# The normalisation of both layer norms on GpSimd instead of VectorE

**Profile.** One profiled execution on the slowest core, in us unless ns is written; L12 is line 12 of the kernel. 1 busy time (PEld: TensorE's weight loads), 2 busy tenths in 40 slices (PEclk: granted clock), 3 DMA queues, 4 the chain that ended last, 5 costly groups with the idle time before them and its releaser, 6 DMA issues.

```text
span 746.2 us, 13200 instructions; the slowest of 8 cores (739.1 to 746.2 us)
## 1 busy us (share of the span) xinstructions
PE 518.6 (69%) x4443; PEld 271.3 (36%) x4443; DVE 636.8 (85%) x751; ACT 652.1 (87%) x651; POOL 178.3 (24%) x141
## 2 busy tenths in 40 slices
PE   1497643687538586459875788757786878797896
PEld 1244321333204232234434344334443444455452
DVE  5688899999999999889999999999999988966351
ACT  2599999999999999999999999999999999973331
POOL 3154202311110055120230353111221151221033
PEclk9789875799757979787999789978999899998999
DMA  8969991810100048720000185311620070008001
GB/s 233 154 112 168 176 194 35 206 50 15 43 1 1 1 103 199 176 60 1 1 29 1 27 244 155 85 58 58 156 71 30 2 197 30 31 32 210 14 37 76
DMA packets 58020, 64.77 MB, mean 87 GB/s; under 512 B 36307, under 2 KB 37731, under 8 KB 57956
## 3 DMA queue, kind: packets, MB, share of 16 engines
q1 hardware_dynamic: 48932, 44.45, 22.8%
q0 software_dynamic: 8208, 19.14, 13.0%
q10 hardware_dynamic: 816, 0.34, 0.2%
HBM read 56.72 MB, written 17.96 MB: 100 GB/s over the span
## 4 chain that ended last, share of the span: by engine, by line
DVE 30%; ACT 20%; issue 18%; PE 15%; DMA 10%; POOL 4%; DVEq 1%; SPq 1%; POOLq 0%; ACTq 0%
ACT s_ring L1072 12%; DVE s_ring L831 11%; ACT s_ring L1067 5%; PE ps_q L1305 3%; DMA s_e<-Ebuf 3%; PE ps_q L1317 3%; DVE s_xk L937 3%; DVE s_bst L769 3%; DMA s_wval<-W_val 2%; DMA Ebuf<-s_w 2%; DVE s_mx L858 2%; POOL s_w L656 2%; PE ps_x L1235 2%; PE ps_q L1169 2%; PE ps_q L1286 2%
## 5 line engine op out<-in xcount | busy, mean ns | idle before, releaser
L831 DVE TENSOR_TENSOR s_ring<-s_D 128x4096 bf16<-128x4096 bf16 (+2 forms) x128 | 299.9, 2346 | 3.6 <-ACT s_bd L1026 2.0
L1072 ACT ACTIVATE s_ring<-s_ring,s_pcols 128x512 bf16<-128x512 bf16 (+1 forms) x378 | 291.2, 860 | 4.0 <-DVE s_ring L831 4.0
L1067 ACT ACTIVATE s_ring<-s_ring,s_bdmgc 128x4096 bf16<-128x4096 bf16 x64 | 232.1, 3655 | 5.5 <-DVE s_ring L831 5.4
L1235 PE MATMUL ps_x<-s_ring,s_bd 128*32 128x256 bf16 (+1 forms) x1512 | 93.3, 352 | 118.7 <-ACT s_ring L1067 56.0
L662 POOL TENSOR_TENSOR s_rs<-s_ve,s_mhalf 128x1 f32<-128x1 f32 (+2 forms) x34 | 54.8, 1612 | 374.8 <-DVE s_ve L774 374.8
L1235 PEld LDWEIGHTS ps_x<-s_ring,s_bd 128*32 128x32 bf16 x1512 | 33.5, 100 | 163.7 <-issue 161.9
L1305 PE MATMUL ps_q<-s_xk,s_wk 128*128 128x256 bf16 x512 | 68.9, 299 | 12.3 <-DVE s_xk L937 8.2
L1286 PE MATMUL ps_q<-s_wcp,s_stageS 128*128 128x512 bf16 x256 | 68.1, 425 | 4.5 <-ACT s_stageS L1099 4.5
L1317 PE MATMUL ps_q<-s_wr,s_xr 128*128 128x512 bf16 x256 | 67.6, 415 | 0.6 <-DVE s_D L810 0.6
L1305 PEld LDWEIGHTS ps_q<-s_xk,s_wk 128*128 128x128 bf16 x512 | 53.2, 107 | 28.8 <-issue 18.6
L646 POOL TENSOR_TENSOR s_x<-s_th,s_x 128x512 f32<-128x512 f32 x24 | 45.8, 1914 | 67.7 <-DVE s_th L955 67.5
(11 more groups left out here) (126 smaller groups left out, 718.1 us busy)
## 6 DMA issues: line engine op xcount, KB each, us to landing
s_v<-VALbuf SPq DMA_DIRECT2D x16, 512.0 KB, 6.4
s_e<-Ebuf SPq DMA_DIRECT2D x32, 256.0 KB, 4.9
s_x<-xs SPq DMA_DIRECT2D x15, 512.0 KB, 7.1
s_xt<-xs SPq DMA_DIRECT2D x13, 512.0 KB, 5.1
out<-s_x POOLq DMA_DIRECT2D x12, 512.0 KB, 3.0
VALbuf<-s_stageS SPq DMA_DIRECT2D x16, 256.0 KB, 4.5
Ebuf<-s_w SPq DMA_DIRECT2D x16, 256.0 KB, 4.4
s_wval<-W_val POOLq DMA_DIRECT2D x8, 256.0 KB, 12.7
```

What stands on the lines that cost most here:

```text
L831: e.tensor_tensor(AP(s_ring[:, :].tensor, ring(G), [[NR * 4096, 128], [2 * w, n], [w, 2], [1, w]]), AP(d, 2 * pi * DW + 1 + offset(G, 0), ...
L1067: e.activation(out=at, in_=at, func=AF.Gelu, bias=s_bdmgc[:, 0:1]).then_inc(a_act, 1)
L1072: k = e.activation(out=at, in_=at, func=AF.Gelu, bias=s_pcols[:, j:j + 1])
L1235: i = e.matmul(logits(G)[32 * cg:32 * cg + 32, w * ht:w * ht + w], s_bd32[:, pi * 128 + v * 32:pi * 128 + v * 32 + 32], act, start=(v == 0 ...
```

**Old kernel.**

| what | value |
|---|---|
| time, median of 3 runs | 746.96 us (746.44 to 748.1) |
| the profiled execution, span of its slowest core | 746.2 us |
| ScalarE busy | 652.1 us (87%) |
| VectorE busy | 636.8 us (85%) |
| TensorE busy | 518.6 us (69%) |
| GpSimd busy | 178.3 us (24%) |
| ring subtraction, 128 on VectorE | 299.9 us, mean 2.35 us |
| chain of waits: VectorE, ScalarE, issue, TensorE, DMA, GpSimd | 30%, 20%, 18%, 15%, 10%, 4% |
| chain of waits at the start | W_val load 18.54 to 35.95 us |

**Task.**

```python
def _layernorm(x, axis=-1, eps=1e-5):
    m = jnp.mean(x, axis=axis, keepdims=True)
    v = jnp.var(x, axis=axis, keepdims=True)
    return (x - m) / jnp.sqrt(v + eps)
...
# x: (2, 8192, 1024), 16 heads, window delta = 64
disp_win = _windows(disp, delta)
val_win = _windows(val, delta)
strain = disp_win - disp[:, :, :, None, :]
bond_act = jax.nn.gelu(strain @ W_strain + rel_emb @ W_pos, approximate=False)
bond_logits = (bond_act @ W_bond)[..., 0]
damage_act = jax.nn.gelu(strain @ W_dmg + b_dmg, approximate=False)
damage = jax.nn.sigmoid((damage_act @ W_dmg_out)[..., 0] + b_dmg_out[0])
logits = bond_logits - 10.0 * damage
weights = jax.nn.softmax(logits, axis=-1)
out = jnp.einsum('bntd,bntde->bnte', weights, val_win)
...
# FFN on y = layernorm(x): xr, xk mix y with the row before
r = jax.nn.sigmoid(jnp.einsum('btc,dc->btd', xr, W_r))
k_act = jnp.square(jax.nn.relu(jnp.einsum('btc,dc->btd', xk, W_k)))
out = r * jnp.einsum('btc,dc->btd', k_act, W_v)
...
x = x + _L0_attn_ref(_layernorm(x, axis=-1), ...)
x = x + _L0_ffn_ref(_layernorm(x, axis=-1), ...)
```

**Modification.** The normalisation of every layer norm is issued by GpSimd, after the power that it needs, with the same operands and operations. Its semaphore is counted by GpSimd, VectorE waits for it before statistics overwrite the mean of an older tile in the same slot, and the planner is told a cost of 1.4 us on GpSimd in place of 1.0 (0.9) on VectorE, so that it orders all engines anew.

```diff
@@ -181,7 +181,7 @@
             else:
                 add(("ln", t), "dve", 1.9, ((("lns", t - 2),) if t > 0 else ()) + begun, (), (), 6 + 2 * (t + 1), 10.0)
             add(("rs", ("ln", t)), "pool", 1.1, (("ln", t),), (), (), 0.0, 0.0)
-            add(("lns", t), "dve", 1.0, (("rs", ("ln", t)),), ("T", f"{pair_at(t)}{k}") if c else ("T",), (), 0.0, 10.0)
+            add(("lns", t), "pool", 1.4, (("rs", ("ln", t)),), ("T", f"{pair_at(t)}{k}") if c else ("T",), (), 0.0, 10.0)
             add(("trl", t), "pe", 1.0, (("lns", t), ("cident",)), ("Q",), (("lns", t),), 0.0, 10.0)
             add(("lnev", t), side("lnev", t), took("lnev", t), (("trl", t),), (), (("trl", t),), 0.0, 10.0)
             for h in range(2):
...
@@ -237,7 +237,7 @@
                 add(("x2", t, h), "dve", 0.68, (("cp", t, h), ("ldx2", t)), (), (("cp", t, h),), 0.0, p)
             add(("ln2", t), "dve", 1.9, (("x2", t, 1),) + ((("ln2s", t - 2),) if t > 1 else ()), (), (), 0.0, p)
             add(("rs", ("ln2", t)), "pool", 1.1, (("ln2", t),), (), (), 0.0, 0.0)
-            add(("ln2s", t), "dve", 1.0, (("rs", ("ln2", t)),), ("T",), (), 0.0, p)
+            add(("ln2s", t), "pool", 1.4, (("rs", ("ln2", t)),), ("T",), (), 0.0, p)
             y = () if t % 2 else ("y",)
             add(("ytr", t), "pe", 1.0, (("ln2s", t),), ("Q",) + y, (("ln2s", t),), 0.0, p)
             add(("yev", t), side("yev", t), took("yev", t), (("ytr", t),), (), (("ytr", t),), 0.0, p)
...
@@ -275,7 +275,7 @@
     add(("xx2",), "dve", 1.4, (("xcp",),), (), (("xcp",),))
     add(("ln2", HALO), "dve", 1.6, (("xx2",),))
     add(("rs", ("ln2", HALO)), "pool", 1.1, (("ln2", HALO),))
-    add(("ln2s", HALO), "dve", 0.9, (("rs", ("ln2", HALO)),), ("T",), ("x23",))
+    add(("ln2s", HALO), "pool", 1.4, (("rs", ("ln2", HALO)),), ("T",), ("x23",))
     add(("xytr",), "pe", 0.9, (("ln2s", HALO),), ("Q",), (("ln2s", HALO),))
     add(("xyev",), "dve", 0.2, (("xytr",),), (), (("xytr",),))
     for nm in ("W_val", "MASK", "W_cproj", "W_kT", "W_rT", "W_vT"):
...
@@ -513,7 +513,7 @@
     RSNO = {st[1]: i + 1 for i, st in enumerate(st for st in PLAN["pool"] if st[0] == "rs")}
 
 
-    TOK = [st for st in PLAN["dve"] if st[0] in ("lns", "ln2s")]
+    TOK = [st for st in PLAN["pool"] if st[0] in ("lns", "ln2s")]
     TOKNO = {st: i + 1 for i, st in enumerate(TOK)}
 
     STAGED = {k: [st[0:2] for st in PLAN["pe"] if st[0] in ("val", "app") and st[2] == 0 and USE[("in",) + st[:2]][0] == k]
...
@@ -655,6 +655,20 @@
                     e.wait_ge(l_dump, 16 * t)
                 e.tensor_tensor(s_w[:, :].rearrange("p (a h j) -> p a h j", a=2, j=64), expd(t),
                                 AP(s_sm[:, :].tensor, 0, [[16, 128], [8, 2], [1, 8], [0, 64]]), ALU.mult).then_inc(g_norm, 1)
+            elif st[0] in ("lns", "ln2s"):
+                t = st[1]
+                key = ("ln" if st[0] == "lns" else "ln2", t)
+                k, n = lnset(key), TOKNO[st]
+                x = x_tile(t)[0] if st[0] == "lns" else s_x2[3][0:1, :] if t == HALO else s_x2[place(t)][:, :]
+                p = x.shape[0]
+                e.wait_ge(g_rs, RSNO[key])
+                if st[0] == "lns":
+                    e.wait_ge(x_tile(t)[1], x_tile(t)[2])
+                before = [u for u in TOK[:n - 1] if USE[u][0] == USE[st][0]]
+                if before:
+                    e.wait_ge(*read_by(before[-1]))
+                e.tensor_scalar(out=s_tok[USE[st][0]][0:p, :], in0=x, scalar1=s_mv[0:p, 2 * k:2 * k + 1],
+                                scalar2=s_rs[0:p, k:k + 1], op0=ALU.subtract, op1=ALU.mult).then_inc(g_tok, 1)
             elif st[0] == "rs":
                 k, n = lnset(st[1]), LNNO[st[1]]
                 p = 64 if st[1] == ("ln", HALO) else 1 if st[1][1] == HALO else 128
...
@@ -681,7 +695,7 @@
             t = st[1] if len(st) > 1 else HALO
             if nm == "ldx":
 
-                e.wait_ge(v_tok, TOKNO[("lns", t - 1 if t > 4 else 0)])
+                e.wait_ge(g_tok, TOKNO[("lns", t - 1 if t > 4 else 0)])
                 e.dma_start(out=s_xt[:, :], in_=d_xs[64 + 128 * t:192 + 128 * t, :]).then_inc(l_xt, 16)
             elif nm == "zero":
                 k = st[1]
...
@@ -765,6 +779,9 @@
                         b, n = USE[("xcp", h) if t == HALO else ("cp", t, h)]
                         e.wait_ge(free[b], n)
                 p = x.shape[0]
+                before = [u for u in TOK if lnset(("ln" if u[0] == "lns" else "ln2", u[1])) == k and LNNO[("ln" if u[0] == "lns" else "ln2", u[1])] < LNNO[st]]
+                if before:
+                    e.wait_ge(g_tok, TOKNO[before[-1]])
                 for h in range(2):
                     own.mark(e.bn_stats(out=s_bst[0:p, 12 * k + 6 * h:12 * k + 6 * h + 6], in_=x[:, 512 * h:512 * h + 512]))
                 own.hold(e)
...
@@ -773,18 +790,6 @@
                 own.hold(e)
                 e.tensor_scalar(out=s_ve[0:p, k:k + 1], in0=s_mv[0:p, 2 * k + 1:2 * k + 2], scalar1=1e-5,
                                 scalar2=None, op0=ALU.add).then_inc(v_var, 1)
-            elif nm in ("lns", "ln2s"):
-                t = st[1]
-                key = ("ln" if nm == "lns" else "ln2", t)
-                k, n = lnset(key), TOKNO[st]
-                x = x_tile(t)[0] if nm == "lns" else s_x2[3][0:1, :] if t == HALO else s_x2[place(t)][:, :]
-                p = x.shape[0]
-                e.wait_ge(g_rs, RSNO[key])
-                before = [u for u in TOK[:n - 1] if USE[u][0] == USE[st][0]]
-                if before:
-                    e.wait_ge(*read_by(before[-1]))
-                e.tensor_scalar(out=s_tok[USE[st][0]][0:p, :], in0=x, scalar1=s_mv[0:p, 2 * k:2 * k + 1],
-                                scalar2=s_rs[0:p, k:k + 1], op0=ALU.subtract, op1=ALU.mult).then_inc(v_tok, 1)
             elif nm == "disp0ev":
                 ht = st[1]
                 b = filled(("disp0", ht))
...
@@ -1152,7 +1157,7 @@
             elif nm == "trl":
                 t = st[1]
                 b = empty(st)
-                e.wait_ge(v_tok, TOKNO[("lns", t)])
+                e.wait_ge(g_tok, TOKNO[("lns", t)])
                 w = 64 if t == HALO else 128
                 for cb in range(8):
                     i = e.transpose(TB[b][:, cb * w:cb * w + w], s_tok[USE[("lns", t)][0]][0:w, cb * 128:cb * 128 + 128], s_ident[0:w, 0:w])
```

More of the change, by code:

```diff
@@ L499, in build_nc @@
     v_own, v_init = sem("v_own"), sem("v_init")
-    v_var, v_tok, v_arg, v_comb, v_norm = sem("v_var"), sem("v_tok"), sem("v_arg"), sem("v_comb"), sem("v_norm")
+    v_var, g_tok, v_arg, v_comb, v_norm = sem("v_var"), sem("g_tok"), sem("v_arg"), sem("v_comb"), sem("v_norm")
     v_mix, v_xarg, v_xmax, v_xw = sem("v_mix"), sem("v_xarg"), sem("v_xmax"), sem("v_xw")
@@ L593, in x2_done @@
         elif t == 3:
-            e.wait_ge(v_tok, TOKNO[("ln2s", HALO)])
+            e.wait_ge(g_tok, TOKNO[("ln2s", HALO)])
         else:
-            e.wait_ge(v_tok, TOKNO[("lns", t + 1)])
+            e.wait_ge(g_tok, TOKNO[("lns", t + 1)])
     def normed(t):
@@ L698, in sync_program @@
             elif nm == "ldx1":
-                e.wait_ge(v_tok, TOKNO[("lns", HALO)])
+                e.wait_ge(g_tok, TOKNO[("lns", HALO)])
                 e.dma_start(out=s_x2[3][0:1, :], in_=d_xs[63:64, :]).then_inc(l_x2[3], 16)
@@ L1292, in tensor_program @@
                 b = empty(st)
-                e.wait_ge(v_tok, TOKNO[("ln2s", t)])
+                e.wait_ge(g_tok, TOKNO[("ln2s", t)])
                 for cb in range(8):
```

**Predicted.** The prediction took ScalarE to set the pace between 150 and 600 us, with VectorE close behind, and expected no gain there. It summed 747 + 2.3 (start) + 1.2 (last tiles) = 750.5 us, range 744 to 757.

**Outcome.** Slower: a run takes 6.0% more time than it did.

| | before | after |
|---|---|---|
| time, median of 4 runs | 747.53 us | 792.18 us |
| ratio, 95% interval | | 1.0602 (1.0575 to 1.0629) |
| profiled execution, slowest core | 746.2 us | 791.7 us |

A forecast was written before the change was run, and what follows sets the result against it.

The forecast's parts named there:

- The side: Whole kernel: whether the change makes it faster or slower; slower was given 0.63, within 0.2% 0.17, faster 0.2.
- the duration, taken as 1.3 to 1.9 us: One normalisation on GpSimd, estimated at 1.3 to 1.9 us from a 128x1024 GpSimd multiplication of 1.89 us.
- The sum for the middle: Between 150 and 600 us: VectorE's relief and its losses to collisions were to cancel, so no gain.
- VectorE's relief of 28 us: Some 34 operations of 0.81 us leave VectorE, 28 us in total.
- 27 us that its ring subtractions lose: Three in five of 34 normalisations fall on a VectorE subtraction into the ring, each costing 1.3 us: 27 us.
- ScalarE's idle time, taken as 8 to 10 us: Three stretches between 150 and 600 us: all that a lighter VectorE could give back, 8 to 10 us.
- The engines' new order, "a few us either way": Whole kernel: the replanned order of the engines adds a few us in either direction.
- The start: +2.3 us by the W_val load: Start: normalisations ahead in GpSimd's order push the W_val load from 14.28 to about 16.6 us, +2.3 us.
- The last tiles: +1.2 us: From 600 us on: ScalarE is no longer full, a tile's steps follow in latency, about +1.2 us.
- The other side, 742 us: Fewer collisions, VectorE sheds 15 to 20 us, ScalarE's gaps shrink 8 against 3 lost: 742 us; faster had chance 0.2.

**Why the prediction was wrong.**

**The main cause.** The kernel went from 747.53 to 792.18 us because one normalisation of 128x1024 takes 3.78 us on GpSimd where it took 0.81 on VectorE, and each stands between statistics and TensorE's transposes in an order that is fixed beforehand and was made for 1.4 us. Those are the undisturbed durations; the means over the 34 are 4.61 and 0.96 us. With the old order kept and GpSimd normalising, the kernel took 792.39 us; with GpSimd working on only 128 columns in that order and the others left zero (0.80 us undisturbed, 1.62 on average), 753.12 us. That is 39.3 us for the duration alone. With the planner told 3.8 us, all else as changed, it took 764.53 us: so 27.7 us hang on an order that did not know the duration. The two figures overlap and are not to be added. TensorE's clock explains neither: the 128-column run has the lower granted clock of its pair (0.822 against 0.836 on the profiled cores), and the run told 3.8 us the same as the changed kernel (0.837).

**The side was right, the size was not.** Slower was forecast, by 3.5 us (750.5, range 744 to 757); it was 44.65 us. The side came from a delay at the start and one in the last tiles, while most of the loss arose in the middle, where none was forecast; that it came out is luck to that extent.

**The step that failed: the duration, taken as 1.3 to 1.9 us.** It was read off another operation with the same output, the multiplication of the softmax weights, a tensor-tensor form of 1.89 us. The normalisation is a tensor-scalar form with two operations and takes 3.78 us, twice the upper bound. When GpSimd did a tensor-tensor multiplication in its place (the mean left out), that took 1.89 us and the kernel 776.71 us. The Trainium skill, in "GPSIMD Engine Reference", section 4.1 "Engine selection", holds elementwise work with two inputs to be about 2 times slower on GpSimd and work with one input to be "roughly line-rate". On the first, the multiplication of the softmax weights took 1.89 us on GpSimd and 1.22 on VectorE, 1.5 times. This case's traces disagree on the second: the one-input normalisation was 4.7 times slower (3.78 against 0.81 us) and twice as long as the two-input form. The measurement decides.

**The sum for the middle was zero; it was nearly all of the loss.** It was argued that VectorE's relief of 28 us cancels with 27 us that its ring subtractions lose when they collide with GpSimd's operations, and that a later end of each normalisation costs nothing there. The collisions were over-counted: the ring subtractions grew from 299.9 to 304.9 us, not by 27, and VectorE's busy time fell by 23.6 us. The row that they were read from, 3.67 us in place of 2.28, was beside a two-input multiplication; a subtraction that started during a normalisation took at most 3.3 us, and 2.3 when it started 1.1 us or more into it. The other direction was left out: a normalisation that starts during a subtraction waits for it (5.62 us in place of 3.78), which is part of why the mean is 4.61 us. ScalarE's idle time, taken as 8 to 10 us over the three stretches, was 11.6 in the trace, which changes nothing here. With 246 us of tensor-scalar work that nothing uses added on GpSimd to the kernel before, the large ring subtractions took 275.3 us against 276.4. So VectorE was in fact relieved, and the kernel did not gain, because the latency was no longer free: the 21st ring subtraction was 5.7 us late, the last 39.8 us. The trace shows two paths, of which neither was tested by itself. TensorE works in order and waited 84.1 us for normalised tiles in place of 35.4, with the logits behind them. And the single x buffer of the first norm is loaded again only after it is normalised: at 147 us a normalisation of 3.79 us and a load of 6.39 us behind it left VectorE waiting 3.84 us, the ring subtraction late, and ScalarE idle for 4.76 us; in all, the statistics waited 9.1 us for this buffer against 2.6. ScalarE's idle time between 150 and 600 us rose from 11.6 to 43.7 us. Reading that ScalarE was busy 148.92 of 150 us said what could be gained; it did not say that latency has room.

**The engines' new order, "a few us either way".** This was mis-sized as well: with the same work on GpSimd, the order made for 3.8 us took 764.53 us and the one made for 1.4 us 792.18, 27.7 us more. One order was run for each of the two estimates, so chance in the order is not excluded. What the new order costs by itself stays open. With VectorE normalising in it the kernel took 771.87 us, 24 us above before, though it was not made for that. With GpSimd on 320 columns (1.44 us undisturbed as the planner assumed, 2.34 on average) it took 764.97 us, 17.8 us above before. The old order would take some 762.6 us at that mean, an estimate on a straight line between 753.12 us (mean 1.62 us) and 792.39 us (4.60). With the full duration the old order loses no less than the new one. Which displaced piece of work costs time was not found.

**The start: +2.3 us by the W_val load.** The load did move, by 7.6 us (issued at 21.91 in place of 14.28 us), three times the forecast, as three normalisations of 3.78 us stand ahead of it. But the chain of waits after the change does not run through it: it runs through the normalisations and the transposes to the first ring subtraction. That was 4.8 us late, the tenth 4.7 and the 21st 5.7, so the start cost about twice the forecast and was not made up. The term was on the right spot for a reason that held only in the chain before.

**The last tiles: +1.2 us.** From the last ring subtraction to the end 5.7 us were lost (104.6 us against 98.9). In the changed kernel it is not the duration: with 320 columns in the same order this stretch took 105.0 us. In the old order the duration does count there, with 108.8 us for all columns and 99.6 for 128.

**The other side, 742 us,** rested on VectorE shedding 15 to 20 us. It shed 23.6 and the kernel did not gain; even with 128 columns in the old order, 0.80 us undisturbed, the kernel took 753.12 us, 5.9 us more than before.

**What to carry to other kernels.**

Before moving an operation to GpSimd, take its duration from a row of the same form (operation class, number of operations, columns), not of the same output shape, and follow who waits for it: relieving VectorE, 95% busy, earned nothing here, where the result feeds an in-order queue and frees a single buffer. When a static order is derived from cost estimates, a wrong estimate can itself cost time; here telling the planner 3.8 in place of 1.4 us brought back 27.7 us. And test a move in the old order as well as in the new, and set the mean duration in each run beside the undisturbed one: with 320 columns it was 2.34 us where 1.44 was meant, so that run does not separate the order from the duration.

**What the runs showed of the hardware.**

- A tensor-scalar operation with two operations (f32 in, bf16 out) took on GpSimd, undisturbed, 0.79, 1.22, 1.43 and 3.77 us for 128, 256, 320 and 1024 columns: about 0.37 us fixed and 3.3 ns per column, an estimate from these four. A tile of one row took as long as one of 128 rows (3.77 us).
- Multiplying f32 by a broadcast f32 into bf16, with two inputs, took 1.89 us for 1024 columns, half of that.
- The two forms disturb VectorE differently. In the same order of work the 116 large ring subtractions took 292.2 us beside 34 normalisations in the two-input form and 280.8 beside 34 of the tensor-scalar form, which are twice as long. In the old order they took 276.4 us without, and 275.3 with 124 tensor-scalar operations added. It was GpSimd's operations that were stretched: a tensor-scalar of 256 columns that takes 1.22 us alone averaged 1.99 us.
- Who waits goes by who started first. In the changed kernel, normalisations that started 0.15 to 0.39 us after a ring subtraction of 2.3 us took 5.55 to 6.69 us in place of 3.78. Ring subtractions that started 0.2 to 0.45 us after a normalisation took 2.87 to 3.30 us (but in one case, at 0.27 us, the normalisation was held up instead, to 6.05 us), and those that started 1.1 us or more after one took 2.3, though it went on for up to 2.7 us: so the tensor-scalar form held VectorE up only in its first 1.1 us or so, an estimate from these. The two-input form did so to its end: subtractions that started 0.33, 0.85 and 1.36 us after one of 1.89 us took 3.72, 3.19 and 2.68 us.
